# Copies of transposed quarters behind the evacuations, and alternating roundings at the start of the fifth tile

## The edit

For tiles 1 to 3 the copy of the transposed quarter of the tile before moves up on VectorE: from the end of steps 2 to 5 to the place directly behind the evacuation (and its maximum), ahead of the norm of the next tile (`dv_ln2a`, `dv_ln2b`, `dv_ln2c`). On ScalarE, the four roundings of tile 3 no longer stand ahead of the first silu of tile 4; they alternate with the first two silus, as they do in tiles 1 to 3.

```diff
@@ VectorE, for t in range(TQ)
         for oc in range(8):
             dv_h(t, oc)
+            if 0 < t <= NPT and 2 <= oc < 6:
+                dv_hqe(t - 1, oc - 2)
             if t == 1 and oc == 1:
                 mean_dv2(2)
             if t + 1 < TQ:
...
                 if oc == 5 and t % 2 == 0 and 2 * PAIR0 + 2 <= t < TQ:
                     dv_e(t // 2 - 1, 1)
-            if 0 < t <= NPT and 2 <= oc < 6:
-                dv_hqe(t - 1, oc - 2)
             if (t, oc) == FIRST_D:
@@ ScalarE, for t in range(TQ)
         us = ffn_units.get(t, {})
-        early = 0 < t <= LAG
+        early = 0 < t <= LAG + 1
         for oc in range(8):
             if early and oc < 2:
                 ac_hq(t - 1, 2 * oc)
                 ac_silu(t, oc)
                 ac_hq(t - 1, 2 * oc + 1)
             else:
                 ac_silu(t, oc)
...
-        if t >= LAG:
+        if t > LAG:
             for g in range(4):
                 ac_hq(t, g)
```

## What the kernel has to compute

```python
# x: 4 x 4096 x 1024, float32; 16 heads, inner width 4096
def attn(hidden_states, ...):
    q = softmax((hidden_states @ Wq.T + bq) @ Wfq.T + bfq, axis=-1)
    k = softmax((hidden_states @ Wk.T + bk) @ Wfk.T + bfk, axis=-1)
    v = hidden_states @ Wv.T + bv
    q, k, v = (split(q), split(k), split(v))
    scores = einsum('bhsd,bhtd->bhst', q, k)
    probs = scores / sum(scores, axis=-1, keepdims=True)
    return einsum('bhst,bhtd->bhsd', probs, v)      # heads joined again

def _act_quant(x):                                  # whole numbers in -128..127, by row
    scale = 127.0 / clip(max(abs(x), axis=-1, keepdims=True), 1e-05)
    return clip(round(x * scale), -128.0, 127.0) / scale

def _bitlinear(x, w):                               # w in -1, 0, 1 times its mean size
    return einsum('bsi,oi->bso', _act_quant(x), _weight_quant(w))

def ffn(x, w_gate, w_up, w_down):
    gate = silu(_bitlinear(x, w_gate))
    up = _bitlinear(x, w_up)
    return _bitlinear(gate * up, w_down)

x = x + attn(layernorm(x), ...)
x = x + ffn(layernorm(x), ...)
```

## The kernel as it stood

| | us |
|---|---|
| median of 3 runs (lowest, highest) | 1125.54 (1125.37, 1129.32) |
| the profiled execution's own time | 1126.85 |
| its span on the slowest core (core 6) | 1125.3 |
| spans of the eight cores | 1114.3 to 1125.3 |
| TensorE matmuls busy | 1057.1 (94%) |
| VectorE busy | 741.0 (66%) |
| ScalarE busy | 498.2 (44%) |
| GpSimd busy | 262.2 (23%) |

### Its profile

How to read it: one execution, slowest core, us unless ns; L and a number is a source line. 1 busy time by engine, 2 the same in 40 slices (tenths; PEclk the granted TensorE clock), 3 DMA queues, 4 the chain that set the end, 5 groups by cost and what they waited for, 6 DMA issues and landing times.

```text
span 1125.3 us, 13690 instructions; the slowest of 8 cores (1114.3 to 1125.3 us)
## 1 busy us (share of the span) xinstructions
PE 1057.1 (94%) x5414; PEld 499.3 (44%) x5414; DVE 741.0 (66%) x1293; ACT 498.2 (44%) x603; POOL 262.2 (23%) x148
## 2 busy tenths in 40 slices
PE   4899879999989989998889999799999999999998
PEld 2444434454444534444434444344444444444443
DVE  4626655667657658767664877887776876777644
ACT  3535767787888846655441221222222223222220
POOL 0000001023343320453321494401302212220210
PEclk9999999999999999999899999899999999999999
DMA  8996997799979975156313505144335326404413
GB/s 267 303 316 207 330 326 265 250 320 307 315 244 330 310 220 158 50 159 162 134 50 84 122 19 103 30 93 94 73 78 122 64 58 122 94 20 94 94 38 112
DMA packets 176640, 183.94 MB, mean 163 GB/s; under 512 B 144960, under 2 KB 149056, under 8 KB 169152
## 3 DMA queue, kind: packets, MB, share of 16 engines
q1 hardware_dynamic: 154720, 155.81, 48.8%
q10 hardware_dynamic: 21856, 27.27, 8.0%
HBM read 139.01 MB, written 26.21 MB: 147 GB/s over the span
## 4 chain that ended last, share of the span: by engine, by line
PE 70%; DVE 11%; ACT 8%; DMA 7%; issue 3%; POOL 1%; ACTq 0%; SPq 0%; DVEq 0%; POOLq 0%
PE ps L773 36%; PE ps L548 13%; PE ps L733 12%; PE ps L711 5%; DMA wst<-wuT 4%; ACT ek L1452 2%; DVE nm L977 1%; ACT wg L492 1%; DVE lg L973 1%; PE ps L578 1%; DMA wst<-wgT 1%; ACT wu L492 1%; ACT wst L478 1%; DMA stage<-wfqT 1%; DVE hmid L1380 1%
## 5 line engine op out<-in xcount | busy, mean ns | idle before, releaser
L773 PE MATMUL ps<-wu,aqT 128*128 128x512 fp8e4 x1024 | 244.8, 382 | 6.1 <-DVE hmid L1380 6.1
L773 PE MATMUL ps<-wg,aqT 128*128 128x512 fp8e4 x1024 | 247.8, 386 | 2.0 <-DVE aqT L1255 2.0
L1526 ACT ACTIVATE silu<-ps,l 128x512 f32<-128x512 f32 x128 | 87.4, 685 | 298.8 <-PE ps L773 284.8
L1380 DVE SCALAR_TENSOR_TENSOR hmid<-ps,l,silu 128x512 f32<-128x512 f32 x128 | 95.8, 749 | 120.4 <-PE ps L773 86.0
L1573 POOL TENSOR_SCALAR hmid<-hmid,hsc 128x1024 f32<-128x1024 f32 x64 | 94.3, 1491 | 284.8 <-DVE hsc L1401 202.5
L773 PEld LDWEIGHTS ps<-wu,aqT 128*128 128x128 bf16 x1024 | 101.0, 99 | 130.1 <-DVE hmid L1380 6.6
L773 PEld LDWEIGHTS ps<-wg,aqT 128*128 128x128 bf16 x1024 | 99.3, 99 | 113.2 <-issue 5.5
L548 PE MATMUL ps<-wck,xT 128*128 128x512 bf16 x512 | 120.1, 390 | 8.3 <-ACT vst L1469 8.3
L464 POOL TENSOR_SCALAR wst<-wst,msum 128x2048 f32<-128x2048 f32 x42 | 83.2, 1986 | 153.0 <-DMA wst<-wuT 86.0
L1536 ACT ACTIVATE hqs<-hmid 128x1024 bf16<-128x1024 f32 x64 | 67.2, 1056 | 109.5 <-POOL hmid L1573 108.9
L548 PE MATMUL ps<-wv,xT 128*128 128x512 bf16 x448 | 102.8, 384 | 1.3 <-DVE wcq L1014 1.3
(11 more groups left out here) (147 smaller groups left out, 1301.1 us busy)
## 6 DMA issues: line engine op xcount, KB each, us to landing
wst<-wuT SPq DMA_DIRECT2D x26, 1024.0 KB, 14.9
wst<-wgT SPq DMA_DIRECT2D x26, 1024.0 KB, 10.3
xr<-x_own SPq DMA_DIRECT2D x32, 512.0 KB, 8.5
wst<-wdT ACTq DMA_DIRECT2D x16, 1024.0 KB, 5.8
wst<-wdT SPq DMA_DIRECT2D x13, 1024.0 KB, 9.4
s_hq<-hqs SPq DMA_DIRECT2D x26, 512.0 KB, 4.2
xr<-x_oth SPq DMA_DIRECT2D x16, 512.0 KB, 12.3
y<-xr SPq DMA_DIRECT2D x16, 512.0 KB, 3.4
```

Source lines behind the costliest of these rows:

```text
L773: pe(lambda e, c=c: e.matmul(out, a[:, c * 128:c * 128 + 128], w8[:, c * DI + 512 * oc:c * DI + 512 * oc + 512], start=(c == 0), stop=(c = ...
L1380: dv(lambda e: e.scalar_tensor_tensor(hmid[:, 512 * oc:512 * oc + 512], U[oc % 2], l2[:, s + 6:s + 7], sl, op0=ALU.mult, op1=ALU.mult), [a ...
L1526: ac(lambda e: e.activation(silu[:, (oc % 2) * 512:(oc % 2) * 512 + 512], G[oc % 2], ACTF.Silu, bias=0.0, scale=l2[:, s + 5:s + 6]), [at(" ...
```

## Forecast, written ahead of the run

The prediction took TensorE to bound the kernel, standing still in tiles 1 to 4; its terms 2.3 + 2.3 + 1.5 + 4.9 = 11 us gave 1114.5 us, between 1110 and 1120.

## Measured

Run time went down by 1.0%.

| | before | changed kernel |
|---|---|---|
| median, us (lowest, highest), 4 runs each | 1127.21 (1125.37, 1129.32) | 1115.47 (1113.08, 1118.33) |
| ratio of the times | | 0.9896, 95% interval 0.9864 to 0.9929 |
| profiled execution, slowest core (core 6), span in us | 1125.3 | 1114.0 |

The changed kernel is faster by 1.0% (0.7% to 1.4%): about 11.7 us, at 1115.5 us. In some executions the cores of one die run at a lower granted clock and the kernel takes up to 14% longer; the medians and ratios of this document leave these out.

A forecast was written before the change was run, and what follows sets the result against it.

The forecast's parts named there:

- The copy directly behind the evacuation: Tile 3, step 2: the copy ends about 2.15 us earlier, out of TensorE's wait of 4.38 us; tile 2 the same.
- What stayed: Tile 3: the remaining 2.2 us of waiting stay, because the evacuation waits for a silu that the change leaves late.
- The speed regained behind the wait: Tile 3: eight matmuls took 3.62 us against 1.89 elsewhere; what they may regain was expected to be mostly used up.
- the 2.3 us forecast for each of tiles 2 and 3: Tiles 2 and 3: gain taken for each, from equal TensorE waits of about 4.4 us.
- Tile 1: 1.5 us: Tile 1: 1.5 us gained of the 2.1 us that TensorE waits there.
- The start of tile 4: 4.9 us: Start of tile 4: one rounding, not four, ahead of the first silu gains 4.9 us together.
- Both halves of the term: Start of tile 4: the wait of 3.13 us is covered, and eight matmuls behind it (3.55 us) regain about 1.7.
- That the gain reaches the end: After tile 4: TensorE has no idle time from 592 to 700 us, so the gain was expected to last.
- The forecast's way to a loss: Copies delay the next tile's norm, step 6 transposes wait, the 6.1 us wait near 705 us grows: about 1130 us; slower 0.04.

## Afterwards

### Why the prediction was right

**The main cause.** TensorE stood still in tiles 1 to 4 for small work that was ready but stood behind other work in its engine's order: on VectorE the copy of a transposed quarter behind the norm of the next tile, on ScalarE the first silu of tile 4 behind four roundings. The change took 12.6 us away there, waits and slow matmuls behind them (mean of the eight cores: 120.6 us before, 108.0 after, over the same instructions), where 11 were forecast, and by the mean nothing of it was lost later. The measured time fell by about 11.7 us (ratio 0.9896, interval 0.9864 to 0.9929), to 1115.5 us, where 1114.5 was forecast. The two parts work apart from each other: with the copies moved alone the kernel took 1112.67 us and with the roundings alternating alone 1116.96, against 1121.85 for the kernel before beside them; in the four tiles the two took away 8.4 and 4.7 us, together 13.1. That the time met the forecast within 1 us is in part luck: the interval of the gain is 8 to 15 us, and on the slowest core of the profiled executions the four tiles gave 9.0 us, a start 3.7 us earlier, which the change cannot have caused, helped, and 1.4 us came back later.

**The copy directly behind the evacuation: 2.2 us less waiting in each of tiles 2 and 3.** This was right to a tenth. The waits of 4.38 us fell to 2.17 (tile 3, core 6). What stayed was forecast to be due to the silu of step 2, which the change leaves late. That was shown: ScalarE stood still for 2.96 us ahead of a weight rounding that waits for GpSimd, and this silu stood behind it. With that weight rounding moved one step later, on top of the change, the waits of 2.2 us were gone and tiles 2 and 3 took 31.7 and 24.4 us, not 34.8 and 26.9 (means of the cores).

**The speed regained behind the wait: "mostly used up" by later copies.** The forecast was that faster matmuls would only meet VectorE's later work earlier and wait for it. True of tile 2, too careful for tile 3. In tile 2 of core 6 eight matmuls behind the wait fell from 3.52 to 1.89 us, but three new waits came, 0.66, 1.07 and 0.50 us, and the tile became 1.15 us shorter (36.57 to 35.42). In tile 3 of that core no new wait came, and the whole 2.85 us (29.83 to 26.98) stayed: 2.21 from the wait, and the rest from transposes and matmuls behind it that were a little faster. The trace of before had the room for it: in tile 3 the second copy ended at 551.34 us, and TensorE came for it only at 552.78. By the mean of the cores, the 2.3 us forecast for each of tiles 2 and 3 measured 2.6 and 3.1.

**Tile 1: 1.5 us.** It measured 2.0 by the mean, and nothing on core 6 (32.74 and 32.73 us), the core from which the term was worked out. There the old waits of 2.1 us gave way to others of 0.17, 1.22 and 0.50; a small operation of the norm ahead of the late copy took 1.89 us instead of 0.22, while GpSimd scaled weights. On other cores the old waits were longer, 3.5 to 4.1 us on six of the seven, so that more could go: on core 0 tile 1 went from 34.45 to 31.07 us. The slowest core of one execution isn't the typical one for every term.

**The start of tile 4: 4.9 us.** It measured 4.95 us (19.25 to 14.30), and the same with the roundings alone. The first silu of the tile now starts 0.96 us after the first rounding, and no longer behind four that take 4.34. Both halves of the term came as forecast on core 6: the wait of 3.13 us went, and the matmuls behind it fell from 3.55 to 1.89 us. The Trainium skill, "TensorE: Matmul & The Clock Gate", section "What's actually happening", says that a gate passes half or all of TensorE's clock pulses depending on how busy it has been lately; by that rule, filling a gap can give back more than the gap. The trace agrees: closing 3.1 us of waiting made this stretch 5 us shorter.

**That the gain reaches the end.** Right by the mean: from the first matmul of the down product on, the kernel took 537.8 us before and 536.1 with the change, and 536.0 to 537.5 in every variant. Core by core it varied, from 4.9 us less to 2.9 us more. The forecast's way to a loss was that the norm of the next tile comes late and that a wait for an evacuation, behind the norm's small operations on VectorE, grows. It came true only in small parts: on core 6, 0.5 us at the transposes of step 6 in two tiles, and 6.6 against 6.1 us for that wait (in tile 6); on core 1, 5.1 against 4.0 us and another 1.3 later. On four other cores the wait fell from between 5 and 6.7 us to about 1.8 and came in tile 5.

The traces show what this wait goes by. While GpSimd adds in tiles 5 and 6, the norm's small operations with two inputs take 1.46 to 2.16 us, not 0.16 to 0.22. On core 3, five of them did so before and three with the change, and the wait was 5.0 and 1.8 us; on core 6 it was five and six, and 6.1 and 6.6 us.

**All four copies, not one.** With only the first of a tile's four copies moved up, the four tiles took 120.8 us, as before (120.6), and the kernel 1123.78 us in a single run, within the range of the kernel before beside it (1120.71 to 1126.77): the first wait fell to 2.16 us, and the next copy, behind twelve small operations of the norm, made a new one of 2.20. So the gain of the copies is that of an order kept through all four steps.

### What to carry to other kernels

Where an engine works strictly in order, put what frees another engine's buffer ahead of what only the next tile needs, and do it at every step of the chain: moved at one step alone, the wait turned up again at the next one. When a forecast leaves part of a wait standing, name the instruction that holds it; here a weight rounding one place too early on ScalarE was worth another 5.6 us in the same tiles (108.0 to 102.4 us). And take a term that differs from core to core from more cores than the slowest.

### What the runs showed of the hardware

The same wait did not always cost the same. With the copies moved alone, every core waits 3.1 us at the start of tile 4, but the matmuls behind it ran at full speed on four cores and not on the other four. TensorE's timeline on core 0 of that run:

```profile
556.84 0.29 PE L690 MATMUL ps<-kvs,eld 128*128 128x130 bf16 x2 [3.13 <-DVE tmp L1177]
556.96 1.89 PE L773 MATMUL ps<-wg,aqT 128*128 128x512 fp8e4 x8
558.69 1.89 PE L773 MATMUL ps<-wu,aqT 128*128 128x512 fp8e4 x8
```

and on core 5:

```profile
555.36 0.29 PE L690 MATMUL ps<-kvs,eld 128*128 128x130 bf16 x2 [3.13 <-DVE tmp L1177]
555.49 3.08 PE L773 MATMUL ps<-wg,aqT 128*128 128x512 fp8e4 x8
558.36 2.43 PE L773 MATMUL ps<-wu,aqT 128*128 128x512 fp8e4 x8
```

Behind the wait the granted clock is 1.00 on core 0 (556.84 to 560.40 us) and 0.67 on core 5 (555.36 to 560.60 us), where part of the matmuls ran at the lower level, 1.2 GHz. The start of tile 4 took 17.58 us on core 0, 19.27 on core 5 and 20.51 on core 2, where both groups behind the wait were slow (3.62 and 3.07 us). In the same way a wait of 2.17 us was followed by slow matmuls in tile 3 of the changed kernel and by matmuls of 1.89 us in its tile 2. What is lost at the lower clock behind a wait is therefore not given by the wait's length alone: here it was between 0 and 2.9 us for the same 3.13. What decides it, no run here shows.
